# Norms and top-8 routes of groups 1 to 7 moved from the projection block into the first expert stage, and a mask ring of 4 tiles instead of 5

## The chip, the cores and the metric

The kernel runs on one core of a Trainium2 chip. Its engines are TensorE (PE), VectorE (DVE), ScalarE (ACT), GpSimd (POOL) and SyncE (SP), which here only issues DMAs. The metric is the time of one execution on the device in microseconds (us).

## The reference, cut to what matters

The model has four layers, each an attention-like block and a mixture of experts, every one with a layer norm in front and a sum behind. The input has 4096 tokens of 128 features. The change touches the border between the two halves of layer 0: a state space block, and a mixture of 64 experts of which each token uses 8, plus one shared expert.

```python
# attention half of layer 0, its end
return y @ Wout + b_out + res
# mixture of experts of layer 0, on the layer norm h of that sum
logits = jnp.einsum('bsh,he->bse', h, router_w)
affinity = jax.nn.sigmoid(logits)
top_scores, top_idx = jax.lax.top_k(affinity, 8)
top_w = top_scores / (jnp.sum(top_scores, axis=-1, keepdims=True) + 1e-09)
router_mask = ...          # top_w in the places of the chosen experts, else 0
expert_act = jax.nn.silu(gate_out) * up_out
routed = jnp.einsum('bsei,eih->bsh', expert_act * router_mask[..., None], expert_down_k)
return shared + routed
```

All experts are computed for all tokens, and the mask of weights, which is zero for 56 of 64 experts, multiplies the hidden activations. Layer 1 then has an attention with Fourier features of learned angles (the names `angles`, `fourier`, `features` in the code), and three other mixtures of experts follow.

## The kernel before

The tokens are 8 groups of 512, each group 4 tiles of 128. The work is four blocks of code, one after the other, each with its own program for each engine: the state space block (`ssm`), the projection block (`project`), the long pipeline (`flow`), which holds everything from the experts of layer 0 to the end, and a short set-up ahead.

**The projection block** goes through the groups. For each, PE multiplies `y` by `Wout` (`output`, L2666), DVE adds it to the residual and takes statistics (`add`), POOL makes the reciprocal deviation, ACT normalizes (`normalize`, L2716), PE transposes, ACT and DVE split the result into a high and a low half (`hi`, `lo`), PE multiplies by the router (12 products, each in the three-product form `mm3` of L100 to L102), ACT applies the sigmoid, DVE chooses the best 8 and divides by their sum (L2771 to L2785), PE transposes the weights and ACT copies them out. SP sends each group's rows of weights to DRAM (`send_masks`), from where the experts later load them spread over the partitions. Between these turns the class `Prepare` prepares the parameters of the later attentions: transposes (`turn_squares`, `turn_others`), small products (`multiply`), copies and high halves on ACT (L480 to L511), low halves on POOL (L567), exponents on ACT (L515 to L522) and a temperature on DVE (L537 to L541). At the end SP saves two tiles of these constants to DRAM (`keep`, L433), because the pipeline needs their memory.

**The pipeline** runs over *chunks*. A chunk of layer 0 is two experts for one group: gate and up products on PE (`gate_up`, 6 products of 128x512), sigmoid-like activation on ACT (L1360), two products on DVE, the first with the mask tile, the second with the up half (L1701, L1707), a high half on ACT (L1186), a low half on POOL (L1790), and three down products on PE into `ypsum`, three chunks behind the gate (`DOWN_LAG`). 32 masked chunks and one shared chunk make a group, so layer 0 has 8 x 33. In the first group each chunk's parameters are loaded and split too (`split_first`, two chunks ahead). The masks come by DMA into a ring of tiles (`MASK_RING`), asked for `MASK_AHEAD` chunks before use.

Everything else is a *step*: tables such as `ATT_STEPS` name for each engine at which chunk position a step is placed, and the class `Plan` sorts the steps of all groups by position. Each engine's loop does at position `at` first the steps that are due and then its part of the chunk. So the tables set the order by hand. While group g+1's chunks of layer 0 run, the finished group g goes through its sum, norm and the whole attention of layer 1; those are the steps between the chunks. A step of attention for group g thus lies in the stretch of group g+1. Steps that turn tokens on PE share one bank of PSUM, `T`, in a fixed order.

At the head of the pipeline ACT, DVE and POOL wait for the mask rows of all groups and for both saves:

```python
def rows_gone(eng):
    for g in range(GROUPS):
        eng.wait_ge(k.mask_out[g], 16)
    eng.wait_ge(k.later_out, 32)
```

## Time and profile before

| what | value |
|---|---|
| time, median of 3 runs | 1892.89 us (1891.4 to 1894.09) |
| span of the profiled execution | 1890.9 us |
| mean granted TensorE clock | 0.941 |
| PE busy | 1682.0 us, 89% |
| DVE, ACT, POOL busy | 63%, 52%, 45% |

The profile has one execution, whose span from the first to the last instruction is 1890.9 us; the span is all that is known of that execution's own time, and it lies 2.0 us under the median of the timed runs. Times in the rows are counted from the start of the span. Busy shares are averages over all blocks. A row of a timeline gives the start, the length, the engine, the line of the kernel, the instruction with output and inputs, how many of its kind follow each other, and in brackets how long the engine had been idle and what ended that.

### The profile page before, as it was taken

How to read it: one execution, taken by the hardware profiler on the slowest of the kernel's cores; microseconds unless marked ns; L12 is line 12 of the kernel's file. 1: busy time of each engine (PE TensorE's matmuls, PEld its weight loads, DVE VectorE, ACT ScalarE, POOL GpSimd, SP SyncE). 2: the span in 40 equal slices, each digit the busy share in tenths (PEclk: the TensorE clock that was granted, in tenths of full speed). 3: DMA queues.
4: the chain of work that ended last, by engine and by line, in shares of the span. 5: the costliest groups of instructions: out<-in, count | busy, mean ns of one | idle time of the engine just before them, and what ended most of it. 6: DMA issues, size and time to landing. Idle time of an engine off the chain costs nothing.

```text
span 1890.9 us, 25425 instructions
## 1 busy us (share of the span) xinstructions
PE 1682.0 (89%) x7972; PEld 1274.4 (67%) x7972; DVE 1189.4 (63%) x2754; ACT 990.3 (52%) x1926; POOL 852.3 (45%) x866
## 2 busy tenths in 40 slices
PE   5989998699999999999989888888998888888899
PEld 5979988477676767676767556665665455555565
DVE  5552447586777776868677635544456666668765
ACT  3612415565556566565656566766555444454442
POOL 2940302356454545454545543434468666651100
PEclk9989977799999999999999989989899888889999
DMA  6001001584232323232323542221011001012233
GB/s 87 1 2 25 1 15 32 146 202 118 93 96 89 101 84 103 87 97 91 97 93 113 151 114 62 73 80 35 23 24 29 23 23 24 23 34 84 79 108 94
DMA packets 131182, 134.91 MB, mean 71 GB/s; under 512 B 56614, under 2 KB 75306, under 8 KB 131050
## 3 DMA queue, kind: packets, MB, share of 16 engines
q1 hardware_dynamic: 120904, 132.35, 25.0%
q10 hardware_dynamic: 10146, 0.94, 0.6%
q8 instruction: 65, 1.06, 0.2%
q14 instruction: 67, 0.55, 0.1%
HBM read 127.93 MB, written 5.31 MB: 70 GB/s over the span
## 4 chain that ended last, share of the span: by engine, by line
PE 40%; DVE 18%; ACT 13%; issue 7%; POOL 4%; DMA 2%; SPq 1%; DVEq 0%; ACTq 0%; POOLq 0%
PE ypsum L1156 7%; PE flow_G L100 4%; PE flow_G L102 4%; PE flow_G L101 3%; DVE flow_a L1701 2%; DVE flow_a L1707 2%; DVE flow_phi L1485 2%; PE flow_U L100 2%; POOL flow_alo L1790 2%; PE flow_U L101 2%; PE flow_U L102 2%; ACT flow_ahi L1186 1%; DMA flow_raw<-in_L_ffn_expert_down_k 1%; ACT xn_tokens L1218 1%; PE flow_side L100 1%
## 5 line engine op out<-in xcount | busy, mean ns | idle before, releaser
L1790 POOL TENSOR_TENSOR flow_alo<-flow_a,flow_ahi 128x512 fp32r<-128x512 f32 x264 | 341.5, 1294 | 338.3 <-ACT flow_ahi L1186 337.8
L100 PE MATMUL flow_G<-xn_hi,flow_hi 128*128 128x512 f32 x520 | 284.6, 547 | 37.0 <-DVE flow_a L1701 21.3
L1701 DVE TENSOR_TENSOR flow_a<-flow_G,flow_mask 128x512 f32<-128x512 f32 x256 | 175.6, 686 | 160.8 <-ACT flow_G L1360 138.6
L1360 ACT ACTIVATE flow_G<-flow_G 128x512 f32<-128x512 f32 x256 | 148.9, 582 | 140.7 <-PE flow_G L102 140.2
L101 PE MATMUL flow_G<-xn_lo,flow_hi 128*128 128x512 f32 x520 | 213.1, 410 | 0.0
L102 PE MATMUL flow_G<-xn_hi,flow_lo 128*128 128x512 f32 x520 | 212.6, 409 | 0.0
L1707 DVE TENSOR_TENSOR flow_a<-flow_U,flow_a 128x512 f32<-128x512 f32 x296 | 204.6, 691 | 9.9
L1186 ACT ACTIVATE flow_ahi<-flow_a 128x512 fp32r<-128x512 f32 x264 | 165.4, 627 | 85.4 <-DVE flow_a L1707 83.9
L1799 POOL TENSOR_TENSOR flow_b<-flow_b,flow_mask 128x512 f32<-128x512 f32 x96 | 127.0, 1328 | 144.7 <-ACT flow_b L1364 73.7
L1799 POOL TENSOR_TENSOR flow_a<-flow_a,flow_mask 128x512 f32<-128x512 f32 x96 | 127.6, 1340 | 105.8 <-ACT flow_a L1364 56.5
L100 PEld LDWEIGHTS flow_G<-xn_hi,flow_hi 128*128 128x128 f32 x520 | 102.4, 197 | 104.3 <-issue 44.1
L100 PE MATMUL flow_U<-xn_hi,flow_hi 128*128 128x512 f32 x328 | 132.4, 404 | 13.8 <-DVE flow_a L1707 11.8
L1156 PE MATMUL ypsum<-flow_b,flow_raw_late 128*128 128x512 f32 x256 | 144.3, 650 | 0.0
L1156 PE MATMUL ypsum<-flow_a,flow_raw_late 128*128 128x512 f32 x256 | 134.3, 607 | 2.0 <-ACT y_features L1186 1.7
L101 PE MATMUL flow_U<-xn_lo,flow_hi 128*128 128x512 f32 x328 | 131.1, 400 | 0.0
L102 PE MATMUL flow_U<-xn_hi,flow_lo 128*128 128x512 f32 x328 | 130.8, 399 | 0.0
L101 PEld LDWEIGHTS flow_G<-xn_lo,flow_hi 128*128 128x128 f32 x520 | 102.9, 198 | 38.5 <-issue 30.2
L102 PEld LDWEIGHTS flow_G<-xn_hi,flow_lo 128*128 128x128 f32 x520 | 102.1, 196 | 24.8
L100 PE MATMUL ypsum<-flow_ahi,flow_hi 128*128 128x512 f32 x264 | 104.7, 396 | 1.6 <-ACT y_features L1186 1.6
L1355 ACT ACTIVATE flow_b<-flow_G,ffn_b 128x512 f32<-128x512 f32 x64 | 44.0, 687 | 116.9 <-PE flow_G L102 116.8
L101 PE MATMUL ypsum<-flow_alo,flow_hi 128*128 128x512 f32 x264 | 104.4, 395 | 0.0
L102 PE MATMUL ypsum<-flow_ahi,flow_lo 128*128 128x512 f32 x264 | 103.2, 391 | 0.0
(552 smaller groups left out, 3864.8 us busy)
## 6 DMA issues: line engine op xcount, KB each, us to landing
flow_mask<-mask_rows_top SPq DMA_DIRECT2D x512, 128.0 KB, 3.0
flow_mask<-mask_rows_top SPq DMA_DIRECT2D x64, 256.0 KB, 3.1
flow_mask<-mask_rows_zone SPq DMA_DIRECT2D x64, 256.0 KB, 3.2
flow_mask<-mask_rows_steps SPq DMA_DIRECT2D x32, 256.0 KB, 3.9
x<-in_L_attn_x SPq DMA_DIRECT2D x8, 256.0 KB, 5.9
flow_raw<-in_L_ffn_expert_gate_k SPq DMA_DIRECT2D x16, 128.0 KB, 3.4
flow_raw<-in_L_ffn_expert_up_k SPq DMA_DIRECT2D x16, 128.0 KB, 3.4
flow_raw<-in_L_ffn_expert_down_k SPq DMA_DIRECT2D x16, 128.0 KB, 4.0
```

Source lines behind the costliest of these rows:

```text
L100: pe.matmul(out, w_hi, x_hi, start=start, stop=False)
L101: pe.matmul(out, w_hi, x_lo, start=False, stop=False)
L102: return pe.matmul(out, w_lo, x_hi, start=False, stop=stop)
L1156: pe.matmul(k.ypsum[:, :], h.moe.raw[:, h.n_down, c, :], b_tile(at)[:, :], start=(c == 0), stop=(c == h.chunks - 1)).then_inc(ev["down_don ...
L1186: copy = lambda out, src: act.activation(out, src, ACT.Copy)
L1355: act.activation(b_tile(at)[:, :], gate, how, **kw).then_inc(ev["r_done"], 1)
L1360: act.activation(gate, gate, ACT.Silu).then_inc(ev["r_done"], 1)
L1485: last = dve.scalar_tensor_tensor(out=phi[:, j, :], in0=prev, scalar=q[:, j:j + 1], in1=Z[:, j, m * 64:(m + 1) * 64], op0=ALU.mult, op1=AL ...
L1701: dve.tensor_tensor(out, G[at % 2].psum[:, :], weight, ALU.mult).then_inc(ev["t_done"], 1)
L1707: dve.tensor_tensor(out, U[at % 2].psum[:, :], out, ALU.mult).then_inc(ev["a_done"], 1)
L1790: pool.tensor_tensor(alo[i][:, :], acts[i][:, :], ahi[i][:, :].bitcast(F32), ALU.subtract)\
L1799: pool.tensor_tensor(b_tile(at)[:, :], b_tile(at)[:, :], weight, ALU.mult).then_inc(ev["weighted"], 1)
```

## The change

The projection block keeps the outputs and sums of all 8 groups, but the norm and the route of group 0 only. Those of groups 1 to 7 become steps of the pipeline, in a new table `IN_STEPS`: group g's stand among the chunks of group g-1 in layer 0. The tables give the positions, for instance statistics before DVE's product of chunk 1, the normalization before ACT's activation of chunk 4, the affinities before chunk 14 on PE and 15 on ACT, and the choice before DVE's product of chunk 16. The head of the pipeline waits for the mask rows of group 0 alone and only on ACT; the wait for the two saves moves to chunk 8 (`later_kept`), with the tiles of the saved constants placed where the pipeline first writes later. The ring of masks has 4 tiles, and a mask is asked for 4 chunks ahead.

```diff
-MASK_RING, A_RING, DOWN_LAG, MASK_AHEAD = 5, 4, 3, 5
+MASK_RING, A_RING, DOWN_LAG, MASK_AHEAD = 4, 4, 3, 4
...
+IN_STEPS = {"pe": ((6, "x_turn"), (14, "affinities"), (23, "weights")),
+            "act": ((4.5, "normalize"), (7, "hi"), (15, "affinities"), (24, "weights")),
+            "dve": ((1, "add"), (2, "moments"), (8, "lo"), (15.5, "choose_0"), (16.5, "choose")),
+            "pool": ((3, "rstd"),), "sp": ((25, "rows"),)}
...
+        if kind == "in":
+            return self.hosts[0].chunks * (g - 1) + off
...
-        def rows_gone(eng):
-            for g in range(GROUPS):
-                eng.wait_ge(k.mask_out[g], 16)
-            eng.wait_ge(k.later_out, 32)
+        def later_kept(eng, at):
+
+            if at == 8:
+                eng.wait_ge(k.later_out, 32)
...
-                rows_gone(act)
+                act.wait_ge(k.mask_out[0], 16)
                 split_first(0)
                 split_first(1)
                 steps = plan.steps("act")
                 for at in range(plan.end + 16):
+                    later_kept(act, at)
...
+                def first_stats(g):
+                    n = plan.norm["in", 0, g]
+                    if n:
+                        dve.wait_ge(ev["moments"], n)
+                    dve.memset(k.tick_norm[:, :], 0.0)
+                    for j in range(GT):
+                        last = dve.bn_stats(k.stats[:, j, :], x_tile(g, j))
+                    last.then_inc(ev["stats"], 1)
...
+                def choose_top8(g, first):
+                    n = plan.route[0, g]
+                    if first:
+                        return
+                    link = Chain(dve, ev["choose"], plan.links[0, g])
+                    dve.wait_ge(ev["aff"], n + 1)
+                    dve.memset(k.tick[:, :], 0.0)
+                    for j in range(GT):
+                        last = dve.max(rank[:, j, :], aff64[:, j, :])
+                    link.then(last)
...
+                    for j in range(GT):
+                        dve.match_replace(marked64[:, j, :], rank[:, j, :], aff64[:, j, :], -1.0)
+                    link.then(dve.tensor_reduce(small[:, 0, :], rank[:, :, :], AX_X, ALU.add))
+                    link.then(dve.scalar_tensor_tensor(out=marked64[:, :, :], in0=marked64[:, :, :], scalar=-1.0,
+                                                       in1=aff64[:, :, :], op0=ALU.is_equal, op1=ALU.mult))
+                    link.then(dve.tensor_scalar(tot[:, :], small[:, 0, :], 1e-9, None, ALU.add))
+                    link.then(dve.reciprocal(winv[:, :], tot[:, :]))
+                    dve.tensor_tensor(marked64[:, :, :], marked64[:, :, :],
+                                      winv[:, :].unsqueeze(2).to_broadcast([P, GT, 64]), ALU.mult).then_inc(ev["parts"], 1)
...
                 def body(p):
-                    p(3, weights)
+                    p(3, weights, 1)
                     p(-1, output)
-                    p(1, affinities)
-                    p(0, turn)
+                    p(1, affinities, 1)
+                    p(0, turn, 1)
...
-                send_masks(k, sp, route)
+                send_first_masks(k, sp, route)
                 prep.keep(sp)
```

What this does to the order is shown at three places. The first is SP's queue at the end of the projection block and the head of the pipeline, before. `mask_rows_top` is the DRAM copy of the weights, `later_consts_rows` that of the saved constants.

```order
L576 DMA mask_rows_top<-proj_weights_experts 64x512 x8
L433 DMA later_consts_rows<-prep_later_consts 128x1793
L433 DMA later_consts_rows<-prep_later_consts 128x1666
L2657 UNCONDITIONAL_BRANCH
L1814 UNCONDITIONAL_BRANCH
L1830 DMA flow_mask<-mask_rows_top 64x512 x4
```

And the same place of the change:

```order
L576 DMA mask_rows_top<-proj_weights_experts 64x512
L435 DMA later_consts_rows<-prep_later_consts_2970 128x1793
L435 DMA later_consts_rows<-prep_later_consts_2971 128x1666
L2716 UNCONDITIONAL_BRANCH
L1870 UNCONDITIONAL_BRANCH
L1886 DMA flow_mask<-mask_rows_top 64x512 x4
```

One group's rows stand ahead of the saves instead of eight; the rest of the queue is in the same order.

The second place is ACT in the stretch of group 2, near chunk 15, where `flow_G` is the activation of a chunk and `flow_ahi` its high half. Before:

```order
L1236 ACTIVATE flow_VT<-flow_side,a_vo_bias 128x512
L1360 ACTIVATE flow_G<-flow_G 128x512
L1186 ACTIVATE flow_ahi<-flow_a 128x512
L1360 ACTIVATE flow_G<-flow_G 128x512
```
L1186 ACTIVATE flow_ahi<-flow_a 128x512
L1218 ACTIVATE xn_tokens<-x,flow_shift,ln_rstd 128x128 x4
```

Of the change:

```order
L1254 ACTIVATE flow_VT<-flow_side,a_vo_bias 128x512
L1379 ACTIVATE flow_G<-flow_G 128x512
L1204 ACTIVATE flow_ahi<-flow_a 128x512
L1303 ACT_TABLE_LOAD
L1303 ACTIVATE flow_affinity_experts<-turn 128x256
L1379 ACT_TABLE_LOAD
L1379 ACTIVATE flow_G<-flow_G 128x512
L1204 ACTIVATE flow_ahi<-flow_a 128x512
L1236 ACTIVATE xn_tokens<-x,flow_shift,ln_rstd 128x128 x4
```

The affinities of group 3 now stand between two chunks, with a table load ahead and one behind.

The third place is DVE a chunk later in the same stretch. Before, a length (`flow_r`), the two products of two chunks, and the angles of the attention (`flow_ang`):

```order
L1454 TENSOR_SCALAR flow_r<-flow_side 128x4
L1701 TENSOR_TENSOR flow_a<-flow_G,flow_mask 128x512
L1707 TENSOR_TENSOR flow_a<-flow_U,flow_a 128x512
L1701 TENSOR_TENSOR flow_a<-flow_G,flow_mask 128x512
L1707 TENSOR_TENSOR flow_a<-flow_U,flow_a 128x512
L1462 TENSOR_TENSOR flow_ang<-flow_side,flow_r 128x4x32
```

Of the change:

```order
L1763 TENSOR_TENSOR flow_a<-flow_U,flow_a 128x512
L1567 MEMSET tick 128x1
L1569 MAX flow_rank<-flow_affinity_experts 128x8 x4
L1573 MEMSET tick 128x1
L1575 MATCH_REPLACE flow_best_marked<-flow_rank,flow_affinity_experts 128x64 x4
L1576 TENSOR_REDUCE flow_sum<-flow_rank 128x4
L1577 SCALAR_TENSOR_TENSOR flow_best_marked<-flow_best_marked,flow_affinity_experts 128x256
L1579 TENSOR_SCALAR flow_total_weight<-flow_sum 128x4
L1580 RECIPROCAL flow_inverse_weight<-flow_total_weight 128x4
L1581 TENSOR_TENSOR flow_best_marked<-flow_best_marked,flow_inverse_weight 128x256
L1757 TENSOR_TENSOR flow_a<-flow_G,flow_mask 128x512
L1763 TENSOR_TENSOR flow_a<-flow_U,flow_a 128x512
```

The choice of the best 8 for group 3 now stands between the products of chunks 15 and 16, ahead of the angles, which follow the last row here.

## Rows read from the trace of the kernel before

Stretch g below is the time in which the chunks of group g of layer 0 run.

**Rows 1.** Windows: length, busy PE, PEld, DVE, ACT, POOL, clock, DMA share, GB/s.

```profile
279.99:347.74 67.75, 51.99 (x310) 48.61 (x310) 43.47 (x257) 37.01 (x107) 21.92 (x58) 0.68 0.17 38
...
347.74:356.46 8.72, 0.00 (x1) 0.01 (x1) 0.62 (x2) 1.27 (x3) 0.92 (x5) 0.50 0.85 270
...
356.46:435.67 79.21, 77.42 (x316) 59.28 (x317) 66.69 (x105) 54.11 (x104) 44.21 (x35) 0.98 0.81 193
...
795.65:887.21 91.56, 85.76 (x394) 66.12 (x394) 66.81 (x139) 55.08 (x106) 46.67 (x42) 1.00 0.31 93
```

**Rows 2.** Timeline of SP, ACT, PE, DVE between the two blocks (start, length, instruction).

```profile
347.75 1.07 SPq L433 DMA_DIRECT2D later_consts_rows<-prep_later_consts  x2
...
350.59 3.21 SPq L1830 DMA_DIRECT2D flow_mask<-mask_rows_top  x4
...
355.19 1.35 ACT L1186 ACTIVATE flow_hi<-flow_raw 128x384 fp32r<-128x384 f32 x3 [7.96 <-DMA later_consts_rows<-prep_later_consts]
...
356.46 0.80 PE L100 MATMUL flow_G<-xn_hi,flow_hi 128*128 128x512 f32 x1 [9.85 <-DVE flow_lo L1412]
...
358.83 0.69 DVE L1701 TENSOR_TENSOR flow_a<-flow_G,flow_mask 128x512 f32<-128x512 f32 x1 [1.49 <-ACT flow_G L1360]
```

**Rows 3.** Timeline of PE in the projection block.

```profile
297.25 0.42 PE L440 MATMUL prep<-ident,prep_raw_L_attn_W_out 128*128 128x128 f32 x1
...
298.74 0.42 PE L440 MATMUL prep<-ident,prep_raw_L_attn_Wv 128*128 128x128 f32 x1
...
312.39 3.58 PE L2666 MATMUL ypsum<-ssm_wout,ssm_turned 128*128 128x128 f32 x16
...
317.99 1.95 PE L2666 MATMUL turn<-ssm_wout,ssm_turned 128*128 128x128 f32 x16
```

**Rows 4.** Timeline of ACT, POOL and DVE, end of the preparation.

```profile
329.98 0.26 ACT L506 ACTIVATE a_vo_bias<-prep,prep_raw_b_out 128x1 f32<-128x1 f32 x1
...
337.38 0.45 POOL L567 TENSOR_TENSOR prep_later_consts<-prep_old_r_full,prep_later_consts 128x128 fp32r<-128x128 f32 x1
...
345.89 0.15 DVE L541 TENSOR_SCALAR prep_later_consts<-prep_later_consts 128x1 f32<-128x1 f32 x1
```

**Rows 5.** DMA issues from 346 to 362: KB each, median us to landing.

```profile
flow_mask<-mask_rows_top SPq DMA_DIRECT2D x8, 128.0 KB, 4.1
...
later_consts_rows<-prep_later_consts SPq DMA_DIRECT2D x1, 833.0 KB, 6.6
```

**Rows 6.** Timeline of PE in stretch 5: affinities, first product and next gate.

```profile
842.49 0.17 PE L100 MATMUL turn<-router_hi,xn_hi 128*128 128x8 f32 x1
...
843.74 0.48 PE L100 MATMUL flow_G<-xn_hi,flow_hi 128*128 128x512 f32 x1
```

**Rows 7.** Timeline of ACT in stretch 5: around affinities, and a normalization.

```profile
845.87 1.28 ACT L1285 ACT_TABLE_LOAD   x1
...
848.67 0.58 ACT L1360 ACTIVATE flow_G<-flow_G 128x512 f32<-128x512 f32 x1
...
807.97 1.65 ACT L1218 ACTIVATE xn_tokens<-x,flow_shift,ln_rstd 128x128 f32<-128x128 f32 x4 [1.41 <-POOL flow_shift L1756]
```

**Rows 8.** Timeline of DVE: a top-8 choice, first and last; a later step.

```profile
341.36 0.22 DVE L2773 MAX8 proj_best<-proj_affinity 128x8 f32<-128x64 f32 x1 [0.52 <-issue]
...
343.87 0.42 DVE L2785 TENSOR_TENSOR proj_weights<-proj_selected,proj_selected_inverse 128x256 f32<-128x256 f32 x1
...
855.53 0.96 DVE L1526 TENSOR_SCALAR flow_total_weight<-flow_sum 128x4 f32<-128x4 f32 x1
```

**Rows 9.** Timeline of PE and DVE at the head of stretch 5.

```profile
794.41 0.50 PE L100 MATMUL flow_G<-xn_hi,flow_hi 128*128 128x512 f32 x1 [1.43 <-DVE flow_a L1701]
...
801.92 0.29 DVE L1433 BATCH_NORM_STATS2 ln_stats<-x 128x6 f32<-128x128 f32 x1
```

**Rows 10.** Timeline of DVE and PE in stretch 5, ahead of the Fourier step.

```profile
832.94 0.69 DVE L1701 TENSOR_TENSOR flow_a<-flow_G,flow_mask 128x512 f32<-128x512 f32 x1 [1.99 <-ACT flow_G L1360]
...
839.92 0.63 PE L967 MATMUL flow_side<-ident,flow_phis 128*64 128x128 f32 x4 [0.56 <-ACT flow_phis L1250]
```

More of the change, by code:

```diff
@@ L368, in __init__ @@
         sb = lambda name, shape, dt=F32: k.sb(f"prep_{name}", shape, dt, stack)
-        self.later = {l: sb(f"later_consts{l}", [P, CONSTS[l]], F32R) for l in (2, 3)}
+        second = k.later_at + (4 * CONSTS[2] + 31) // 32 * 32
+        k.later_end = second + 4 * CONSTS[3]
+        self.later = {l: k.at(f"prep_later_consts{l}", [P, CONSTS[l]], F32R, at) for l, at in ((2, k.later_at), (3, second))}
         for l in (2, 3):
@@ L642, in __init__ @@
         self.turn = {s[2:]: n for n, s in enumerate(turns)}
-        self.norm = {s: n for n, s in enumerate(s[2:] for s in turns if s[2:4] != ("moe", 3))}
+        self.norm = {s: n for n, s in enumerate(s[2:] for s in order if s[1] == "x_turn" and s[2:4] != ("moe", 3))}
         self.route = {s[3:]: n for n, s in enumerate(s for s in order if s[1] == "affinities")}
@@ L655, in __init__ @@
                     seen[name] = seen.get(name, 0) + 1
+                if name == "y_turn":
+                    assert self.turn[kind, l, g] == seen.get(name, 0), (engine, name, kind, l, g)
+                    seen[name] = seen.get(name, 0) + 1
                 if name in ROUTE_STEPS:
@@ L687, in steps @@
                     out += [(self.place("att", l, g, off), name, "att", l, g) for off, name in ATT_STEPS[l][engine]]
+                elif g:
+                    out += [(self.place("in", 0, g, off), name, "in", 0, g) for off, name in IN_STEPS[engine]]
         for l, first, every in SPLIT_AT:
@@ L771, in flow @@
         first_2_at = k.spot()
+        assert first_2_at == k.later_at
         sb("first", [P, 2, GROUP])
@@ L774, in flow @@
         sb("second", [P, 1792])
+        rows = sb("weight_rows", [P, GROUP])
+        r2, r, q = sb("r2", [P, GT]), sb("r", [P, GT]), sb("q", [P, GT])
+        top, total, inv = sb("top", [P, GB, 2]), sb("total", [P, GB, 2]), sb("inv", [P, GB, 2])
+        aff, sel, w, rank = (sb(n, [P, GT, E]) for n in ("affinity", "selected", "weights", "rank"))
+        tot, winv = (sb(n, [P, GT]) for n in ("total_weight", "inverse_weight"))
+        small = sb("sum", [P, 4, GT])
+        ks = sb("at2_k_sum", [P, GB])
+        pick = sb("pick", [P, GT, 4, 4])
+        assert k.spot() >= k.later_end
+        aff64, marked64 = (sb(n, [P, GT, 64]) for n in ("affinity_experts", "best_marked"))
         mask = sb("mask", [P, MASK_RING, GROUP])
-        rows = sb("weight_rows", [P, GROUP])
         acts, alo = [], []
@@ L797, in flow @@
         L, PT = (k.at(f"flow_{n}", [P, GB, 384], F32, second_at + 3072 * i) for i, n in enumerate(("L", "PT")))
-        r2, r, q = sb("r2", [P, GT]), sb("r", [P, GT]), sb("q", [P, GT])
-        top, total, inv = sb("top", [P, GB, 2]), sb("total", [P, GB, 2]), sb("inv", [P, GB, 2])
         shift, minus = sb("shift", [P, GT]), sb("minus", [P, 1])
-        aff, sel, w, rank = (sb(n, [P, GT, E]) for n in ("affinity", "selected", "weights", "rank"))
-        tot, winv = (sb(n, [P, GT]) for n in ("total_weight", "inverse_weight"))
-        small = sb("sum", [P, 4, GT])
         third_hi, third_lo = (at + 2 * C * P * 4 for at in (hi_at, lo_at))
@@ L1034, in weights @@
                     out = bank.claim(pe)
+                    chosen = w if l else marked64
                     for j in range(GT):
-                        last = pe.transpose(out[0:route_of(l).e, j * P:(j + 1) * P], w[:, j, 0:route_of(l).e], k.ident[:, :])
+                        last = pe.transpose(out[0:route_of(l).e, j * P:(j + 1) * P], chosen[:, j, 0:route_of(l).e], k.ident[:, :])
                     last.then_inc(ev["parts_turned"], 1)
-                    bank.until(k.masks_done, GROUPS + n + 1)
+                    bank.until(k.masks_done, n + 2)
                 def project_2(g):
@@ L2652, in turns @@
             for n in range(GROUPS + 3):
-                body(lambda lag, f, n=n: f(n - lag) if 0 <= n - lag < GROUPS else None)
+                body(lambda lag, f, groups=GROUPS, n=n: f(n - lag) if 0 <= n - lag < groups else None)
                 if f"after_{n}" in between:
@@ L2732, in body @@
                 def body(p):
-                    p(3, weights)
-                    p(0, normalize)
-                    p(1, affinities)
-                    p(0, hi)
+                    p(3, weights, 1)
+                    p(0, normalize, 1)
+                    p(1, affinities, 1)
+                    p(0, hi, 1)
                 prep.load_some(act, 1)
```

90 lines of the change are left out of this document (49 added, 41 removed).

## The prediction

> **What bounds the kernel now.** I read the page first (PE is busy for 89% of the span, no other engine above 63%), then the windows, one for each stage, then the timeline of the stretches that the change touches, and last the DMA issues. Stretch g is the time from the end of group g-1's chunks to the end of group g's in the first expert stage. In the windows [rows 1] the projection block lasts 67.75 us and no engine fills it: PE works 52.0 us at a mean granted clock of 0.68, DVE 43.5, ACT 37.0. It is a chain, one turn of some 6 us per group. Then come 8.72 us in which nothing computes. In stretch 5, which stands for stretches 2 to 6 (91.3 to 91.6 us each), PE works 85.8 us of 91.56 at full clock, and DVE 66.8. So whatever PE work is put there lengthens the stretch by itself, and the other engines have room on average but not at every place. Stretch 0 is another case: PE 77.4 of 79.2, DVE 66.7, and the DMA engines 0.81 busy.
>
> **What is gained: the front.** Seven norms and routes leave a chain. What remains in the projection is eight outputs, one norm and route, and the attention preparation, and the preparation now sets the end. Its first eight transposes end at 298.74 + 0.42 = 299.2 [rows 3], behind outputs 0 to 2 and the first route, which stay. Behind them PE has outputs 3 to 6, four transposes of weights, eight more of the preparation and its six small products. An output took 3.58 us at the low level of the clock (1.2 GHz) and 1.95 at the high one (2.4 GHz); a transpose at the low level follows the last by (298.74 - 297.25) / 7 = 0.21 [rows 3]. Low level throughout: 4 x 3.58 + 18 x 0.21 = 18.1, so 317.3. High: 4 x 1.95 + 18 x 0.105 = 9.7, so 308.9. From the first copy of the products to the last low half on POOL, before needs 337.38 + 0.45 - 329.98 = 7.85 [rows 4]; exponents and temperature run beside it. So the preparation ends between 316.8 and 325.2, and I take the middle, 321. Before ends it at 346.04 [rows 4], but SP only issues the two saves at 347.75, behind the last group's mask rows [rows 2]. After has one such row, long sent, so the saves go at about 321.2: 26.5 us earlier (22.3 to 30.7).
>
> Second part: ACT, DVE and POOL no longer wait for the saves to land at the head of the expert stage. Before has 356.46 - 347.75 = 8.71 us from the save's issue to the first gate. Without that wait the first split can follow the block's start at 350.59 - 347.75 = 2.84 after the saves, and the gate 356.46 - 355.19 = 1.27 behind it [rows 2]: 4.11, so 4.6 us more. Of this something goes back. The first masks are now queued behind the saves, of which the larger lands 6.6 us after its issue, and masks themselves take 4.1 [rows 5]. They land 2.84 + 4.1 = 6.9 or later after the saves, some 8.4 if the saves hold them up; the first product with a mask starts 358.83 - 356.46 = 2.4 after the gate [rows 2], so it could at 4.11 + 2.4 = 6.5. I take 1.4 lost. Gain 26.5 + 4.6 - 1.4 = 29.7 us, from 25 to 34.
>
> **What it costs: PE in the expert stage.** Each of seven groups brings 4 transposes of the norm, 12 products of the affinities and 4 transposes of the weights. Twelve such products of another route in stretch 5 took 843.74 - 842.49 = 1.25 us, 0.104 each [rows 6]. So 20 x 0.104 = 2.1, and with a little for the refilling of PE at three places (an estimate) 2.2, 15.6 us for seven. Nothing hides it in stretches 1 to 6.
>
> **What it costs: waits.** They fall at two places in each stretch. At its head DVE has no room: PE already waits 1.43 us there for a DVE product [rows 9]. The change puts statistics (four like the 0.29 at L1433 [rows 9], overlapping, about 0.95) and moments (about 0.45) in front of the products of chunks 1 and 2, and on ACT a normalization of 1.65 [rows 7] in front of activation 4, whose product the group's add in chunk 5 follows; the transposes of the norm in chunk 6 need the bank that this add frees. Between zero, if the later stalls swallow it, and 0.95 + 0.45 + 1.65 = 3.05, I take 1.5, and 1.0 in stretch 1, which has no such attention step before it.
>
> The second place is chunks 15 to 20. ACT loads a table, computes the affinities, loads the table back: 848.67 - 845.87 = 2.80 us [rows 7], of which ACT's own idle time takes about half; product 15 comes some 1.5 later. The top-8 choice then stands ahead of product 16 and of the angles: 343.87 + 0.42 - 341.36 = 2.93 us [rows 8]. DVE was idle for 1.99 us at this place [rows 10], so 1.5 + 2.93 - 1.99 = 2.4 us remain, and the angles, the phases and PE's Fourier step, for which PE waits 0.56 already [rows 10], all come that much later. There is no idle time of this size in front of it in stretch 1: 3.0 there. The lower bound is nothing (DVE catches up within the lag of three chunks), the upper the choice at 3.9.
>
> For that upper bound the row is a step on 128x4 numbers that took 0.96 us [rows 8] where a like one took 0.15 [rows 4]. The Trainium skill (SBUF — State Buffer, Who interferes with whom) says that a DVE operation with two SBUF inputs, or in a two-port mode, and a GpSimd one that reads SBUF shut each other out until the first is done. The slow row agrees. By that rule the choice, which has such steps, meets POOL's subtraction of every chunk here and met none before; by the quick rows of the projection it stays at 2.93. By the rule the sum of the costs below is about 6 us larger, by the rows it stands.
>
> Stretch 0: statistics, moments, low half and choice add about 5 us to a DVE that is busy for 66.7 of 79.2 [rows 1], with the 2.2 of PE beside it. I take 4.0.
>
> Sum of the costs: 4.0 + (2.2 + 1.0 + 3.0) + 5 x (2.2 + 1.5 + 2.4) = 40.7 us. No cost: the seven copies of weights and seven DMAs of mask rows (issued 4 chunks, 8.4 us, before the next group's first mask is asked for, against 4.1 to land [rows 5]), POOL's four small steps (POOL is busy for 46.7 of 91.56 [rows 1]). Without that cover the next group's first product would wait for the row and its mask, about 8 us a group. Net 40.7 - 29.7 = 11 us longer: a span of 1901.9, and from the median of 1892.9 (2.0 above the profiled span) 1904.
>
> **The rivals.** (a) The waits are swallowed and only PE's work is added. For it: in stretch 5 the attention route with the same two table loads [rows 7] lengthens its chunk by PE's work alone. Against it: that route has no angles behind it. 15.6 - 29.7 = -14, about 1879; it wins over the forecast once waits are under 14 us in all, 2 a group. Faster. (b) Half the waits: 15.6 + 12.5 - 29.7 = -1.6, about 1891, no change that can be told: a measurement of this kernel tells 0.2%, 3.8 us. (c) The preparation stays at the low clock and ends at 325: gain 25.5, about 1908. (d) Blocked choices: the 0.8 of the slow row [rows 8] on each of seven groups, 6 us more, about 1910. (e) Ring of four masks instead of five: a mask is asked for 8.4 us ahead instead of 10.5 and lands in 4.1 [rows 5]; it decides only from a landing of over 8 us, and then by the excess in each chunk of stretch 0. (f) Table loads exposed in full: 14 x 1.28 [rows 7] = 18 us, with PE's 15.6 and no other wait 33.6, about 1897. The Trainium skill (ScalarE: Activation LUTs, Table sets: the hidden batching unit) advises to batch functions by table set; scattering seven sigmoids among the chunks goes against it, and the rows show its price, two loads each.
>
> **How the numbers follow.** The forecast with its own spread, 1897 to 1911, and (f) have 0.46 together; (c) and (d) 0.12; (a) and what lies between it and the balance 0.27; (b), from 1889 to 1897, 0.13; (e) 0.02. The predicted time is 1904. The range of 1879 to 1912 leaves out about 0.1 at each end. Faster by over 0.2%: 0.27, within: 0.14, slower: 0.59.
>
> **What would show it.** In the changed profile: the saves issued near 321 and the first gate 4 to 5 us behind them (right for the gain); stretches 2 to 6 near 97.7 us, with PE's busy time 2 us up and its waits 4 us up, at the Fourier step above all (right for the cost). Stretches near 94 would mean (a). The prediction is wrong if DVE's delay of 2.4 us ahead of the angles does not reach PE, or if the projection does not end by 326.

## The result, and the profile after

The changed kernel took 1915.43 us (median of 4 runs, 1909.21 to 1919.39) against 1893.49 us for the kernel before beside it: a ratio of 1.0113, 95% interval 1.0091 to 1.0134, 22 us slower. Four more runs of the same code, further below, had a median of 1912.38 us and a ratio of 1.0096 (1.0077 to 1.0115), 19 us. The forecast was 1904, in a range up to 1912.

The profiled execution has a span of 1907.5 us, 16.6 more than before; it is the fastest of its four. The windows of the change by stage, which answer to [rows 1]: the projection block up to the issue of the saves, from there to the first gate, then stretches 0, 1, 2 and 4. The columns are the stretch, its length, busy PE, PEld, DVE, ACT, POOL, the granted clock, the DMA share and GB/s.

```profile
280.03:316.92 36.89, 24.68 (x170) 23.73 (x170) 11.24 (x47) 16.33 (x58) 10.33 (x30) 0.83 0.21 47
316.92:320.41 3.49, 0.00 (x1) 0.01 (x1) 0.62 (x2) 1.17 (x3) 0.91 (x5) 0.50 0.80 324
320.41:409.93 89.52, 82.04 (x336) 62.70 (x337) 71.41 (x145) 59.54 (x114) 46.17 (x39) 0.95 0.78 182
409.93:503.28 93.35, 86.62 (x380) 65.86 (x379) 63.55 (x142) 54.57 (x104) 46.40 (x42) 0.98 0.30 91
503.28:601.65 98.37, 89.79 (x414) 68.91 (x414) 72.43 (x169) 60.37 (x116) 48.38 (x46) 0.98 0.30 88
...
700.15:798.50 98.35, 88.68 (x414) 67.75 (x414) 72.44 (x169) 60.26 (x115) 48.36 (x46) 1.00 0.31 88
```

The first gate comes 36.05 us earlier (320.41 against 356.46). Then stretch 0 is 10.3 us longer, stretch 1 7.7, each of stretches 2 to 6 about 7.0 (98.35 to 98.77 against 91.33 to 91.58), stretch 7, which hosts no moved route, 0.2. That is 53 us, so the end of stretch 7 lies 17.2 us later (1086.66 against 1069.47), and behind it nothing changed (820.8 us to the end, 821.4 before).

The front, by the timeline of SP, ACT, PE and DVE, which answers to [rows 2]:

```profile
316.92 0.81 SPq L435 DMA_DIRECT2D later_consts_rows<-prep_later_consts  x2
...
319.17 3.21 SPq L1886 DMA_DIRECT2D flow_mask<-mask_rows_top  x4
...
319.24 1.35 ACT L1204 ACTIVATE flow_hi<-flow_raw 128x384 fp32r<-128x384 f32 x3 [3.44 <-PEq L58]
...
320.41 0.79 PE L100 MATMUL flow_G<-xn_hi,flow_hi 128*128 128x512 f32 x1 [9.84 <-DVE flow_lo L1432]
...
325.20 0.69 DVE L1757 TENSOR_TENSOR flow_a<-flow_G,flow_mask 128x512 f32<-128x512 f32 x1 [3.91 <-DMA flow_mask<-mask_rows_top]
```

The saves are issued 30.8 us earlier, and the gate follows them after 3.49 us instead of 8.71. But DVE stands idle for 3.91 us ahead of the first product (1.49 before), in the end for a mask that stands behind the saves, and that product starts 4.8 us after the gate instead of 2.4.

In stretch 4, PE's waits that before did not have, or had shorter: for the group's sum at the head, for the normalization behind the attention of an earlier group, for a product, for the Fourier step.

```profile
708.27 0.63 PE L944 MATMUL turn<-ident,xn_tokens 128*128 128x128 f32 x4 [1.12 <-DVE x L1457]
...
740.70 0.66 PE L944 MATMUL turn<-ident,xn_tokens 128*128 128x128 f32 x4 [0.83 <-ACT xn_tokens L1236]
...
744.58 0.50 PE L100 MATMUL flow_G<-xn_hi,flow_hi 128*128 128x512 f32 x1 [1.12 <-DVE flow_a L1757]
...
750.81 0.63 PE L983 MATMUL flow_side<-ident,flow_phis 128*64 128x128 f32 x4 [1.52 <-ACT flow_phis L1268]
```

Before, in the same stretch, the second and the last of these four:

```profile
740.92 0.66 PE L928 MATMUL turn<-ident,xn_tokens 128*128 128x128 f32 x4
...
748.47 0.63 PE L967 MATMUL flow_side<-ident,flow_phis 128*64 128x128 f32 x4 [0.61 <-ACT flow_phis L1250]
```

Counted from one chunk's down product to the next, stretch 4 grew against before by 1.75 at the first (0.45 of it work), 1.3 at the affinities (work), 0.8, 1.6 and 1.0 at the other three, and 0.4 at the weights (work): 6.9 together.

The choice itself, on DVE, in the same stretch (first step, the slow one, the last), which answers to [rows 8]:

```profile
740.01 0.22 DVE L1569 MAX8 flow_rank<-flow_affinity_experts 128x8 f32<-128x64 f32 x1
...
742.11 1.15 DVE L1579 TENSOR_SCALAR flow_total_weight<-flow_sum 128x4 f32<-128x4 f32 x1
...
743.50 0.42 DVE L1581 TENSOR_TENSOR flow_best_marked<-flow_best_marked,flow_inverse_weight 128x256 f32<-128x256 f32 x1
```

And the subtraction on POOL beside it, which ends at 743.23 as the slow step does:

```profile
741.82 1.41 POOL L1845 TENSOR_TENSOR flow_alo<-flow_a,flow_ahi 128x512 fp32r<-128x512 f32 x1 [0.39 <-ACT flow_ahi L1204]
```

The choice lasts 743.50 + 0.42 - 740.01 = 3.91 us there, 1.0 more than in the projection. The slow step takes 1.14 or 1.15 us in each of stretches 2 to 6, and 0.17 in stretch 0. In stretch 1 another step of the choice, on 128x256 numbers, takes 1.35 us instead of 0.42, and the choice 3.87.

In stretch 0 there is no attention, and the chain has no slack. The table load and the activation behind the affinities on ACT:

```profile
360.88 1.28 ACT L1303 ACT_TABLE_LOAD   x1
...
363.87 0.58 ACT L1379 ACTIVATE flow_G<-flow_G 128x512 f32<-128x512 f32 x1
```

DVE idle for its result, then the choice, first and last step:

```profile
364.54 0.69 DVE L1757 TENSOR_TENSOR flow_a<-flow_G,flow_mask 128x512 f32<-128x512 f32 x1 [2.30 <-issue]
...
366.68 0.22 DVE L1569 MAX8 flow_rank<-flow_affinity_experts 128x8 f32<-128x64 f32 x1
...
369.19 0.42 DVE L1581 TENSOR_TENSOR flow_best_marked<-flow_best_marked,flow_inverse_weight 128x256 f32<-128x256 f32 x1
```

and PE waiting behind both, one after the other:

```profile
365.38 0.48 PE L100 MATMUL flow_G<-xn_hi,flow_hi 128*128 128x512 f32 x1 [2.05 <-DVE flow_a L1757]
...
370.37 0.48 PE L100 MATMUL flow_G<-xn_hi,flow_hi 128*128 128x512 f32 x1 [1.35 <-DVE flow_a L1757]
```

The tables and the choice cost 3.0 and 2.2 us over a plain chunk there, one behind the other.

### The profile page after: what moved, and what is told of

Same layout as the page of the kernel before. It is cut to its first block, busy times and chain, and to the rows that moved or that the text cites. A ratio compares the mean times of both kernels' runs of the same rounds, so it can differ in the third digit from the quotient of the medians.

```text
span 1907.5 us, 25445 instructions
## 1 busy us (share of the span) xinstructions
PE 1682.4 (88%) x7972; PEld 1265.5 (66%) x7972; DVE 1191.9 (62%) x2754; ACT 1006.4 (53%) x1940; POOL 852.8 (45%) x866
## 4 chain that ended last, share of the span: by engine, by line
PE 41%; DVE 18%; ACT 10%; issue 8%; POOL 4%; SPq 2%; DMA 1%; DVEq 0%; ACTq 0%; POOLq 0%
PE ypsum L1174 7%; PE flow_G L100 4%; PE flow_G L102 4%; PE flow_G L101 4%; DVE flow_a L1757 2%; PE flow_U L100 2%; PE flow_U L101 2%; PE flow_U L102 2%; DVE flow_a L1763 2%; DVE flow_phi L1516 2%; ACT xn_tokens L1236 1%; POOL flow_alo L1845 1%; PE flow_side L100 1%; DVE flow_at_rneg L1728 1%; PE ypsum L100 1%
## 5 line engine op out<-in xcount | busy, mean ns | idle before, releaser
L1845 POOL TENSOR_TENSOR flow_alo<-flow_a,flow_ahi 128x512 fp32r<-128x512 f32 x264 | 342.0, 1295 | 377.8 <-ACT flow_ahi L1204 377.4
L100 PE MATMUL flow_G<-xn_hi,flow_hi 128*128 128x512 f32 x520 | 286.9, 552 | 47.3 <-DVE flow_a L1757 31.6
L1757 DVE TENSOR_TENSOR flow_a<-flow_G,flow_mask 128x512 f32<-128x512 f32 x256 | 175.6, 686 | 178.0 <-ACT flow_G L1379 116.3
L1379 ACT ACTIVATE flow_G<-flow_G 128x512 f32<-128x512 f32 x256 | 148.8, 581 | 135.4 <-PE flow_G L102 135.1
L1204 ACT ACTIVATE flow_ahi<-flow_a 128x512 fp32r<-128x512 f32 x264 | 165.2, 626 | 96.1 <-DVE flow_a L1763 95.2
L102 PE MATMUL flow_G<-xn_hi,flow_lo 128*128 128x512 f32 x520 | 212.7, 409 | 0.0
L1763 DVE TENSOR_TENSOR flow_a<-flow_U,flow_a 128x512 f32<-128x512 f32 x296 | 204.6, 691 | 9.9
L100 PEld LDWEIGHTS flow_G<-xn_hi,flow_hi 128*128 128x128 f32 x520 | 102.3, 197 | 118.5 <-issue 49.3
L100 PE MATMUL flow_U<-xn_hi,flow_hi 128*128 128x512 f32 x328 | 133.4, 407 | 13.8 <-DVE flow_a L1763 11.8
L102 PE MATMUL flow_U<-xn_hi,flow_lo 128*128 128x512 f32 x328 | 131.7, 402 | 0.0
L102 PEld LDWEIGHTS flow_G<-xn_hi,flow_lo 128*128 128x128 f32 x520 | 102.1, 196 | 25.0
L1236 ACT ACTIVATE xn_tokens<-x,flow_shift,ln_rstd 128x128 f32<-128x128 f32 x220 | 90.4, 483 | 42.1 <-POOL flow_shift L1811 42.1
L100 PE MATMUL ypsum<-flow_ahi,flow_hi 128*128 128x512 f32 x264 | 106.6, 404 | 2.3 <-ACT y_features L1204 1.6
L102 PE MATMUL ypsum<-flow_ahi,flow_lo 128*128 128x512 f32 x264 | 105.8, 401 | 0.0
## 6 DMA issues: line engine op xcount, KB each, us to landing
flow_mask<-mask_rows_top SPq DMA_DIRECT2D x512, 128.0 KB, 3.0
flow_raw<-in_L_ffn_expert_gate_k SPq DMA_DIRECT2D x16, 128.0 KB, 3.7
flow_raw<-in_L_ffn_expert_up_k SPq DMA_DIRECT2D x16, 128.0 KB, 3.7
flow_raw<-in_L_ffn_expert_down_k SPq DMA_DIRECT2D x16, 128.0 KB, 3.9
```

The source lines that it names most:

```text
L100: pe.matmul(out, w_hi, x_hi, start=start, stop=False)
L102: return pe.matmul(out, w_lo, x_hi, start=False, stop=stop)
L1204: copy = lambda out, src: act.activation(out, src, ACT.Copy)
L1236: last = act.activation(k.xn[:, j, :], x_tile(g, j), ACT.Identity, scale=k.rstd[:, j:j + 1], bias=shift[:, j:j + 1])
L1379: act.activation(gate, gate, ACT.Silu).then_inc(ev["r_done"], 1)
L1757: dve.tensor_tensor(out, G[at % 2].psum[:, :], weight, ALU.mult).then_inc(ev["t_done"], 1)
```

## The experiments

Theory W says that the miss is waits of the moved routes, in series; the others are named with each run. Each kernel's profile gives the issue of the saves, the first gate, and the stretches (from copy to copy of a finished group's features on ACT, stretch 0 from the first gate); times are medians.

```
kernel          saves   gate    stretch 0  1      2 to 6           end of 7  time, ratio to before (95%)
before          347.75  356.46  79.21     85.67  91.33 to 91.58   1069.47   1893.49
change          316.92  320.41  89.52     93.35  98.35 to 98.77   1086.66   1915.43  1.0113 (1.0091-1.0134)
after_again     317.66  321.15  89.58     93.25  98.31 to 100.04  1088.85   1912.38  1.0096 (1.0077-1.0115)
before_ring4    344.42  353.13  80.31     85.68  91.41 to 91.63   1067.53   1892.96  1.0009 (0.9992-1.0025)
route_early     316.33  319.81  90.71     90.49  99.76 to 101.62  1095.14   1918.75  1.0142 (1.0097-1.0187)
no_choice       317.46  320.94  87.73     90.26  95.77 to 96.73   1070.48   1898.79  (one run)
no_sigmoid      312.81  316.30  87.21     93.11  96.00 to 98.51   1074.86   1901.76  (one run)
front_all       342.94  347.31  81.58     85.79  91.43 to 91.93   1063.76   1891.84  0.9997 (0.9984-1.0011)
choice_late     312.40  315.89  87.28     95.68  97.00 to 99.10   1081.64   1912.64  1.0104 (1.0090-1.0119)
saves_awaited   312.63  320.52  86.13     93.15  98.31 to 100.02  1085.56   1912.89  1.0104 (1.0089-1.0119)
two_in_front    316.98  320.49  84.79     93.60  98.87 to 99.29   1085.08   1912.52  1.0094 (1.0063-1.0125)
norms_in_front  337.04  340.88  88.19     91.90  96.56 to 98.27   1097.53   1922.30  1.0149 (1.0118-1.0180)
route_13        312.30  315.78  89.84     90.80  98.25 to 102.78  1092.16   1917.43  1.0133 (1.0084-1.0182)
no_small_add    312.71  316.19  87.99     92.90  97.88 to 99.96   1081.43   1908.47  1.0078 (1.0057-1.0099)
```

The saves of one and the same front scatter between 312.3 and 317.7 us (344.4 and 347.8 in the two kernels with the front of before), so the end of stretch 7 is compared through its parts.

**The ring alone**, in the kernel before.

```diff
-MASK_RING, A_RING, DOWN_LAG, MASK_AHEAD = 5, 4, 3, 5
+MASK_RING, A_RING, DOWN_LAG, MASK_AHEAD = 4, 4, 3, 4
```

> The kernel before with a ring of 4 masks, asked for 4 chunks ahead, and nothing else. Theory W (the miss of the prediction, 6 us in stretch 0 and 0.9 in each later one, comes from waits of the moved routes): no change, within 0.2% of before, stretch 0 within 1 us of 79.2. Theory R (the shorter ring starves stretch 0, where loads and masks share one queue): stretch 0 longer by 3 us or more.

No change in the time that can be told; stretch 0 is 1.1 us longer, the others within 0.1. Theory R, which asked for 3 us or more in stretch 0, is out.

**The route three chunks earlier.**

```diff
-"pe": ... (14, "affinities")   "act": ... (15, "affinities")   "dve": ... (16.5, "choose")
+"pe": ... (11, "affinities")   "act": ... (12, "affinities")   "dve": ... (13.5, "choose")
```

> The change with the affinities of the moved routes 3 chunks earlier (before chunk 11 on PE, 12 on ACT) and the choice before DVE's product of chunk 13, where DVE of before stands idle for some 3 us behind PE's projection of the attention. Theory W: the waits at chunks 15 to 20 (3.3 us in each of stretches 2 to 6) go, stretches 2 to 6 fall from 98.4 to 95 to 96, the whole by 12 to 18 us against the change; stretch 0 stays near 89. Theory R: no more than 3 us gained. A third theory, that DVE's total work and not its place counts: no gain.

It missed: the kernel is no faster than the change, and stretch 3, where the clock stays at 1.00, has 99.76 us instead of 98.50. The place has a wait of its own: the affinities now ask for bank `T` while the experts' norm still holds it.

```profile
723.28 0.27 PE L100 MATMUL turn<-router_hi,xn_hi 128*128 128x64 f32 x1 [1.47 <-DVE xn_lo L1480]
```

The choice took 2.94 us in stretches 2 to 6, so no subtraction of POOL held it there, and this did not make up for the new wait. DVE's idle time at a chunk is no sign that a route fits there.

**The choice left out.**

```diff
-                    ... (max, match_replace, sum, mask, 1e-9, reciprocal) ...
-                    dve.tensor_tensor(marked64[:, :, :], marked64[:, :, :], winv ...)
+                    dve.tensor_tensor(marked64[:, :, :], aff64[:, :, :], aff64[:, :, :], ALU.mult)
```

> The change with the top-8 choice of groups 1 to 7 left out (one product of the affinities with themselves stands in its place, so masks of these groups hold squares of affinities). Theory W: stretch 0 shorter by 2 to 3 us (the second of two waits in a row there), stretches 2 to 6 by 2.3 to 2.6 us. Theory R: stretch 0 unchanged at 89.5.

Stretch 0 falls by 1.8, stretch 1 by 3.1, stretches 2 to 4, at full clock, by 2.5 to 2.6 (95.77 to 95.98), and 5 and 6, at 0.98, by 2.0 and 2.1. As theory W had it where the clock stayed, a little under it in stretch 0. In stretch 4 PE's wait for a product is gone and the Fourier step waits as before, but the wait for the normalization stays:

```profile
731.25 0.66 PE L944 MATMUL turn<-ident,xn_tokens 128*128 128x128 f32 x4 [0.84 <-ACT xn_tokens L1236]
...
738.81 0.63 PE L983 MATMUL flow_side<-ident,flow_phis 128*64 128x128 f32 x4 [0.60 <-ACT flow_phis L1268]
```

**The table loads left out.**

```diff
-                                   ACT.Sigmoid, **kw)
+                                   ACT.Sigmoid if l else ACT.Copy, **kw)
```

> The change with the sigmoid of the moved affinities left out (a copy in its place, which needs no table), so 14 table loads are gone and everything else stays. Theory W: stretch 0 shorter by 2 to 3 us (the first of the two waits there), stretches 2 to 6 shorter by 1.0 to 1.6 us, as product 15 no longer comes late. If loads lie in ACT's idle time: no change.

Stretch 0 falls by 2.3, stretches 3 and 5 by 2.5 (96.00 and 96.24), more than theory W gave; stretches 2, 4 and 6 stay at 98.3 to 98.5, and in these the clock fell. Two neighbours of this kernel, stretches 2 and 3:

```profile
496.62:594.91 98.29, 89.90 (x414) 69.01 (x414) 72.41 (x169) 57.74 (x113) 48.39 (x46) 0.98 0.31 88
594.91:690.91 96.00, 88.45 (x414) 68.06 (x414) 71.47 (x169) 57.73 (x113) 48.50 (x46) 1.00 0.32 90
```

The instructions are the same, and the difference is 2.3 us, but two things differ. The granted clock is 0.98 against 1.00, and the slow step of the choice is slow in stretch 2 (as in 4 and 6) and quick in stretch 3 (as in 5), where no subtraction of POOL ran beside it:

```profile
538.54 1.14 DVE L1579 TENSOR_SCALAR flow_total_weight<-flow_sum 128x4 f32<-128x4 f32 x1
...
635.40 0.17 DVE L1579 TENSOR_SCALAR flow_total_weight<-flow_sum 128x4 f32<-128x4 f32 x1
```

By chunks, stretch 2 is 1.6 us longer at the two in which the clock fell and 1.0 at the two behind the choice, with 0.3 given back elsewhere. So the 2.3 us are not the clock's alone, and the 2.5 us that stretches 3 and 5 fell hold a choice of 2.94 us instead of 3.9 as well as the missing loads. In stretch 3 PE's waits for the normalization and for a product are gone, and the one at the Fourier step is left:

```profile
634.76 0.66 PE L944 MATMUL turn<-ident,xn_tokens 128*128 128x128 f32 x4
...
643.13 0.63 PE L983 MATMUL flow_side<-ident,flow_phis 128*64 128x128 f32 x4 [1.35 <-ACT flow_phis L1268]
```

**All routes in front, only the wait moved.** The projection block of before with the later wait for the saves.

```diff
+                    p(3, weights); p(0, turn); ...        # for all 8 groups, as before
+IN_STEPS = {"pe": (), "act": (), "dve": (), "pool": (), "sp": ()}
```

> All eight norms and routes stay in the projection block as before; kept of the change are the later wait for the saves, the place of their tiles and the ring of 4. Theory W: the first gate comes 4 to 5 us after the issue of the saves instead of 8.7, of which 1 to 3 us are lost again where the first product waits for a mask queued behind the saves; all stretches as before; 2 to 4 us faster than before in all. If the wait was only hiding the same transfers: no change.

The gate follows the saves after 4.37 us, the first mask is waited for by 3.1 us, and from the saves to the end of stretch 0 it takes 85.95 us instead of 87.92: 2.0 us gained of 4.3. The time is the same as before within what can be measured (0.9997). Of the versions of the change it is the only one whose interval reaches 1, and it does not beat the kernel before.

**The choice three chunks later.**

```diff
-"dve": ... (15.5, "choose_0"), (16.5, "choose")
+"dve": ... (18.2, "choose_0"), (19.5, "choose")
```

> The change with the choice of the moved routes three chunks later, before DVE's product of chunk 19, behind the angles. Theory W: the Fourier step waits 0.6 us again instead of 1.5, and the wait for a product at chunk 16 goes; stretches 2 to 6 fall by 1 to 2.5 us, stretch 0, which has no angles, stays within 1 us. If only DVE's amount of work there counts, the wait moves to the products of chunks 19 and 20 and the stretch stays at 98.4.

Stretch 2, at full clock, falls by 1.4 to 97.00, inside the forecast of theory W: the Fourier step waits 0.63 us again, and 0.99 is waited for a product behind the choice. Stretches 3 to 6, with clocks of 0.97 and 0.98, lie at 98.05 to 99.10, and stretch 1 is 2.3 us longer at 0.95. The choice takes 2.94 us in each of stretches 2 to 6, so between these it is not the choice that differs. In the end nothing that shows in the time.

**The change again.**

> The change itself, for a second profile and its time beside the others. Theory W: the stretches as in its first profile within 0.5 us each, so the spread of its times (1909 to 1919) lies elsewhere. Theory C (the clock falls behind the short products of the moved affinities, now in one stretch, now in another): the stretches in which the clock falls are others than 1, 2 and 3, and they differ by 1 us or more from profile to profile.

Where the clock is as in the first profile, the stretches agree within 0.1 us. It fell to the low level in stretches 1, 2 and 6 this time (in 1, 2 and 3 the first time); stretch 6 had 100.04 at 0.97 instead of 98.50 at 1.00, stretch 3 98.53 instead of 98.50. So theory C holds in part: the falls move, but one may also cost nothing, where PE would have waited anyway. The two profiles also differ by 6.4 us behind stretch 7 (814.4 against 820.8), in code that the change does not touch.

**The saves awaited at the head**, as before.

```diff
-            if at == 8:
+            if at == 0:
                 eng.wait_ge(k.later_out, 32)
...
+                act.wait_ge(k.later_out, 32)
...
+                dve.wait_ge(k.later_out, 32)
```

> The change with the wait for the two saves put back at the head of the pipeline on ACT, DVE and POOL. Theory W: the first gate 8 to 9 us after the issue of the saves instead of 3.5, the wait for the first mask gone; stretch 0 shorter by 2 to 3 us, in all 1 to 3 us slower than the change. If starting early beside the saves is what lengthens stretch 0 by 10 us, stretch 0 falls to 83 or less and the whole is faster.

The gate comes 7.89 us after the saves, and stretch 0 is 3.4 shorter. From the saves to the end of stretch 0 it takes 94.02 us against 93.01: the early start is worth 1 us, since most of it is waited for again at the mask. The time does not tell them apart.

**Group 1's route in front too.**

```diff
-                    p(3, weights, 1)
+                    p(3, weights, 2)                       # and so for every step
-                elif g:
+                elif g > 1:
```

> The change with group 1's norm and route back in the projection block too, so stretch 0 holds no moved route. Theory W (a moved route costs 7 us in every stretch, also in stretch 0, where the rest of the 10 is the start beside the saves): stretch 0 falls from 89.5 to 81.5 to 82.5; the saves come 3 to 6 us later (seven groups less made the front 31 us shorter, 4.4 each); 1 to 5 us faster than the change. Rival, that a group in front costs its whole turn of 6 us and more: no faster than the change.

The saves come at 316.98 as in the first profile of the change (316.92), but within the scatter of the saves a second group in front may still cost up to 5 us. Stretch 0 falls by 4.7, less than forecast, and stretches 2 to 6, all at 0.98, are 0.5 to 0.7 us longer. The ratio of 1.0094 equals that of after_again (1.0096).

**The norms in front, the routes moved.**

```diff
-"pe": ((6, "x_turn"), (14, "affinities"), ...   "act": ((4.5, "normalize"), (7, "hi"), (15, "affinities"), ...
+"pe": ((14, "affinities"), ...                  "act": ((15, "affinities"), ...
```

> The change with all eight norms in the projection block and only the routes of groups 1 to 7 moved. Theory W: the wait at the head of a stretch (1.1 us) and the norm's transposes (0.45, with refilling 0.6) go, so stretches 2 to 6 fall from 98.4 to 96.5 to 96.9 where the clock does not fall; the waits at chunks 15 to 20 stay. The front gets longer by 10 to 20 us; slower than the change by 0 to 10 us. If the head's waits only move back into the later ones: stretches 2 to 6 stay within 0.5 us of 98.4.

Stretch 4, at full clock, falls to 96.61, 1.7 less, as forecast; the saves come 20.1 us later than in the change. So of the 31 us that the front got shorter, about 20 belong to the norms and 11 to the routes, each to some 5 us by the scatter of the saves, while in a stretch the routes cost 5.2 of the 7.0 (96.61 - 91.40).

**The route one chunk earlier.**

```diff
-"pe": ... (14, "affinities")   "act": ... (15, "affinities")   "dve": ... (16.5, "choose")
+"pe": ... (13, "affinities")   "act": ... (14, "affinities")   "dve": ... (15.5, "choose")
```

> The change with the affinities and the choice of the moved routes one chunk earlier (PE 13, ACT 14, DVE before product 15), so the affinities no longer stand right ahead of the angles' short products on PE. Theory W: the choice has one chunk more until the angles; stretches 2 to 6 fall by 0.5 to 2 us. Theory C (the clock falls behind short products in a row): fewer stretches in which the clock falls than the two or three of the change. If neither: 98.4 as before and falls as often.

Neither theory had it: three stretches (3 to 5) with 102.30 to 102.78 us, one (6) with 98.25. The windows of stretches 4 and 6:

```profile
697.97:800.27 102.30, 94.49 (x414) 73.29 (x414) 71.67 (x169) 60.29 (x116) 48.46 (x46) 0.93 0.29 84
...
903.05:1001.30 98.25, 88.64 (x414) 67.94 (x414) 71.83 (x160) 60.48 (x116) 48.66 (x46) 1.00 0.29 88
```

The choice took 2.94 us in stretch 4 and 3.92 in stretch 6, so it is not what makes stretch 4 the longer one. There PE waited for bank `T` ahead of the affinities, and these ran into a fall of the clock:

```profile
727.03 0.27 PE L100 MATMUL turn<-router_hi,xn_hi 128*128 128x64 f32 x1 [1.46 <-DVE x L1457]
...
728.69 0.40 PE L102 MATMUL turn<-router_hi,xn_lo 128*128 128x64 f32 x1
```

Windows of 2 us show how long it lasted, from 728 to 740:

```profile
726.00:728.00 2.00, 0.96 (x8) 1.00 (x9) 1.76 (x7) 0.47 (x1) 0.67 (x1) 0.95 0.26 95
728.00:730.00 2.00, 2.00 (x9) 1.81 (x9) 0.00 (x0) 0.00 (x0) 0.00 (x0) 0.50 0.10 36
...
738.00:740.00 2.00, 2.00 (x7) 1.52 (x6) 1.25 (x2) 1.12 (x2) 0.76 (x1) 0.50 0.00 0
740.00:742.00 2.00, 2.00 (x9) 1.70 (x8) 1.92 (x18) 0.00 (x0) 1.84 (x4) 0.64 0.46 104
```

**The slow step of the choice left out.** The addition of 1e-9 to the sum is gone.

```diff
-                    link.then(dve.tensor_scalar(tot[:, :], small[:, 0, :], 1e-9, None, ALU.add))
-                    link.then(dve.reciprocal(winv[:, :], tot[:, :]))
+                    link.then(dve.reciprocal(winv[:, :], small[:, 0, :]))
```

> The change without one step of the moved choice, the addition of 1e-9 to the sum of the chosen affinities (128x4 numbers), which took 1.15 us in stretches 2 to 6 beside a subtraction on POOL and 0.17 in stretch 0. Theory B (that step is shut out until POOL's subtraction ends, and this is the 1 us by which stretches 2 to 6 missed the forecast): stretches 2 to 6 fall by 0.9 to 1.2 us to 97.2 to 97.5 where the clock does not fall, stretch 0 by 0.2 or less; in all 4 to 6 us. Rival, that the next step behind it is shut out in its place: stretches 2 to 6 stay within 0.3 us of 98.4. Rival, that the delay is PE's and not the choice's: no change either, with a choice of 2.8 us.

The first rival came true in kind: another step is held. In stretch 4 the last product of the choice now takes 1.19 us instead of 0.42,

```profile
736.75 1.19 DVE L1580 TENSOR_TENSOR flow_best_marked<-flow_best_marked,flow_inverse_weight 128x256 f32<-128x256 f32 x1
```

beside POOL's subtraction, which ends at 737.66:

```profile
736.25 1.41 POOL L1844 TENSOR_TENSOR flow_alo<-flow_a,flow_ahi 128x512 fp32r<-128x512 f32 x1 [0.39 <-ACT flow_ahi L1204]
```

The reciprocal between the two, with one input, ran beside the same subtraction and took 0.18 us, as in the change. The choice lasts 3.50 us instead of 3.91, and stretches 2, 4 and 6, at full clock, fall by 0.4 to 0.5 (97.88 to 98.07), a little more than that rival gave. So the hold comes from the meeting with POOL and not from one step, and the 0.4 us that the choice got shorter came back in full. The ratio of 1.0078 is the lowest of the moved versions; its interval overlaps that of after_again.

## Why the prediction was wrong

The side was right (slower), and the front was gained and the stretches paid as forecast, but the sizes were not, and two terms missed waits: 11 us were forecast, 22 and 19 measured.

**The front (gain 29.7): too small by 3.** The preparation ended earlier than the middle I took, as PE ran at a granted clock of 0.83: the saves 30.8 us earlier instead of 26.5, the gate 5.2 us closer instead of 4.6. The loss at the first mask was 2.4 and not 1.4: the first product started 8.3 us after the saves (325.20 - 316.92), though the gate had come closer to them. Front_all prices the moved wait with its loss: 2.0 where 3.2 was forecast. Together 32.8.

**PE's own work (2.2 a group): right**, 0.45 + 1.3 + 0.4 in stretch 4.

**The head of a stretch (1.5): right**, 1.3 in stretch 4; with the norm's transposes 1.7 by norms_in_front.

**Chunks 15 to 20 (2.4, 3.0 in stretch 1): the step that failed.** It was 3.4 in stretches 2 to 6, at three places instead of one (0.8, 1.6, 1.0). The forecast let the table loads delay product 15 alone, and all of the 2.4 reach PE at the Fourier step. The first place, the normalization on ACT, it did not have: this wait stays when the choice is left out (0.84) and goes with the table loads. The other two places, 2.6 together, go with the choice. The forecast held the choice at 2.93 us by the rows of the projection [rows 8], and gave the 3.9 of a shut-out choice to rival (d). The rival's mechanism was what happened, in each of stretches 2 to 6: 3.91 or 3.92.

The rule of the Trainium skill (SBUF — State Buffer, Who interferes with whom) that stood beside it, by which a DVE step of these kinds and a GpSimd one that reads SBUF wait for each other's end, agrees with the trace: the slow step and the subtraction end together (743.26 and 743.23), and with that step gone a later step with two inputs is held.

How much of the 2.6 the meeting makes is not isolated. A choice shorter by 0.4 gave back 0.4, so its 1.0 may well be 1.0; in the runs in which nothing held the choice (2.94 in route_early, choice_late and stretches 3 and 5 of no_sigmoid) another thing was changed with it. In stretch 1, where the clock fell at these chunks, the whole came to 7.7 instead of 6.2.

**Stretch 0 (4.0): the other size that failed.** From the saves to the end of the stretch the change needs 93.0 us, front_all 85.95, so the norm and route of group 1 cost 7.1 there. The forecast let DVE's room take up part of its 5 us and had no term for ACT's table loads here; but the stretch is full, the loads and the choice cost 3.0 and 2.2 in turn, and either one left out gives back about 2 (2.3 and 1.8). Two_in_front, without this route, came to only 4.7 less, so the price lies between 4.7 and 7.1, and what makes the difference is open.

With these the sum is 7.1 + 7.7 + 35.1 = 49.9 (forecast 40.7) less 32.8 = 17.1, the 17.2 at the end of stretch 7. It has to come out so, as the terms are parts of the same profiles; front_all only sets where the front ends and stretch 0 begins.

**What no term of the sum held: the clock.** The medians differ by 22 and 19 us, the profiled executions by 16.6, so 3 to 5 us are left. The eight runs of the change have spans from 1903.2 to 1917.7 us at mean clocks from 0.955 down to 0.942, broadly the longer the lower. Falls within a stretch cost nothing in stretches 2 and 3 of the change, 1.5 us in after_again and 2.0 in choice_late (98.98 in stretch 4 against 97.00 in stretch 2, with the same choice). That this makes up the rest of the median fits, but the longer runs have no profile, so it is not shown.

**The rivals.** (a) and (b), swallowed waits, are out: the waits are 4.7 a stretch. (c) did not occur. (d) had the right mechanism; that its time of 1910 lies near the measured ones is in part luck, as it had neither the wait for the normalization nor the price of stretch 0. (e), the ring, is out by its own run. (f), table loads with no other wait, is wrong as a whole but its part is real: left out, they give back 2.3 us in stretch 0 and 2.5 in stretches 3 and 5, there together with the hold of the choice. The Trainium skill's advice to batch functions by table set (ScalarE: Activation LUTs, Table sets: the hidden batching unit) agrees with that.

## What to carry to other kernels

A step costs in its new place not its busy time but what it holds up there: seven routes gave back some 1.5 us each in front and cost 5 each in a stretch that PE fills, because ACT, DVE and PE pass the delay on in turn. Price a DVE step among POOL's subtractions by rows that stand among such subtractions, not by rows of the quiet block that it comes from. Where two moved steps lie one after the other in a stretch without slack, add their delays. And before a difference between two like stretches is laid to the clock, look whether every step took the same time in both: in no_sigmoid the choice did not.

## What the runs showed of the hardware that was not expected

The granted clock falls in the midst of a PE that looks busy. In route_13 it stood at 0.50, the low one of its two levels (1.2 GHz), from 728 to 740 us, in windows in which PE is busy for 2.00 of 2.00 us; PE had waited 1.46 us and was amid the twelve short products of the affinities when it fell. The Trainium skill (TensorE: Matmul & The Clock Gate, Part 1) says that a monitor sets this clock by how busy PE has been lately; the fall behind a wait fits, its length amid full windows is not explained by these rows. In the first profile of the change the falls of stretches 1 to 3 lay between 440 and 446, 535 and 541, 634 and 640 us (0.72 in each of these windows), behind the affinities of a moved route, which began at 437, 533 and 631; in the kernel before stretches 2 to 6 had none. Why one stretch is hit and its twin is not stays open.

POOL's 128x512 subtraction held up a 128x4 step of DVE from 0.17 to 1.15 us, and when that step was gone a 128x256 product from 0.42 to 1.19, while a 128x4 reciprocal between them was not held (0.18).
